# Rebuilding the last stage of a small Perceiver kernel: recurrence carries, group norm and MLP on one core

## The diff under test

The diff is cut to its core. Values, state and mask buffers keep their places. Forms for the recurrence are mixed and projected in another order, each signalled alone. The head sums and the power take 128x8 instead of 64x16. The blocks of U and P are written in five pieces. A carry is now 128x8: ACT copies it from PSUM, and DVE widens the carries to 128x128 blocks in two groups between its reads. Group norm subtracts the mean with one product by a centring matrix. The MLP's 64x512 tiles become 128x256, with the two halves of a row on two halves of the partitions, so their maxima are exchanged. The bias of the values is added where `oT` is copied. In the attention, the transposition of the row maxima and the saving of a pair's outputs stand at other places of the loop for odd and even pairs. The numbers of fillers change.

```diff
-        head_sum, head_inv, head_wide = take("mask", H, N), take("mask", H, N), take("mask", C, N)
+        head_sum, head_inv, head_wide = take("mask", H // 2), take("mask", H // 2), take("mask", N)
+        carry = take("mask", (SEGS - 1) * D).rearrange("p (c j) -> p c j", j=D)
...
-        am = take("values", 9, N)
+        am = take("values", 10)
         place["ctxT"] = 0
-        up_, den_, hint = [take("ctxT", INNER, N) for _ in range(3)]
+        up_, den_, hint = [take("ctxT", INNER // 2) for _ in range(3)]
...
+        SAVE_AT = [7, 5]
+        ORDER = "rkawb"
+        CARRY_GROUPS = [(0, 4), (4, 7)]
...
+            def head_power(k):
+                pool.wait_ge(once("head_var"), k)
+                pool.tensor_tensor(head_inv, head_sum, mhalf[:, 0:H // 2], ALU.pow).then_inc(once("head_pow"), 1)
+                pool.wait_ge(once("head_pow"), k)
+            head_power(1)
+            head_power(2)
...
-                        if c == BCH - 2 and p + 1 < PAIRS:
+                        if c == BCH - 2 and p + 1 < PAIRS and p % 2 == 0:
                             max_rows(L, p + 1)
                         if p + 1 == PAIRS and c >= 3:
                             combine(L, range(4 * (c - 3), min(4 * (c - 2), H - 2)))
                         k = BCH * p + c
                         if k and k % 2 == 0:
                             weigh(L, (k - 2, k - 1))
+                        if c == BCH - 2 and p + 1 < PAIRS and p % 2:
+                            max_rows(L, p + 1)
...
+                if turn == 3:
+                    turn_over(4)
                 pe.wait_ge(o_norm, turn)
                 nc.tensor.transpose(outb[1][:, 0:N], o[:, :], ident[0:N, 0:N]).then_inc(o_T, 1)
+                if turn == 3:
+                    turn_over(2)
...
+            turn_over(15)
             ln_transpose(4)
-            turn_over(9)
-            pe.wait_ge(once("mixed"), 1)
-            for i, name in enumerate(("W_r", "W_k", "W_v")):
-                mm(bank[0][:, 64 * i:64 * i + 64], W(name), mix[:, i, :], start=True, stop=True)
-            mm(bank[1][0:64, 0:64], W("wla"), mix[:, 3, :], start=True, stop=True)
-            mm(bank[1][0:64, 64:128], W("ala"), mix[:, 4, :], start=True, stop=True).then_inc(once("rwkv_proj"), 1)
+            turn_over(7)
+            for i, name in enumerate(("wla", "ala")):
+                pe.wait_ge(once("mixed"), i + 1)
+                mm((bank[1], wide[0])[i][0:64, 512 * i:512 * i + 64], W(name), mix[:, i, :],
+                   start=True, stop=True).then_inc(once("lora_in"), 1)
+            pe.wait_ge(once("mixed"), 3)
+            mm(wide[0][:, 0:64], W("W_k"), mix[:, 2, :], start=True, stop=True).then_inc(once("k_proj"), 1)
+            for i, name in ((0, "W_r"), (1, "W_v")):
+                pe.wait_ge(once("mixed"), i + 4)
+                last = mm(bank[0][:, 64 * i:64 * i + 64], W(name), mix[:, i + 3, :], start=True, stop=True)
+            last.then_inc(once("rv_proj"), 1)
...
+            def head_sums(k):
+                pe.wait_ge(once("squared"), k)
+                for half in range(2):
+                    last = mm(outb[0][64 * half:64 * half + 64, 0:8], tmpA, const("head")[:, 8 * half:8 * half + 8],
+                              start=True, stop=True)
+                last.then_inc(once("head_sums"), 1)
+            def over_rows(k):
+                pe.wait_ge(once("widened"), k)
+                for half in range(2):
+                    r = slice(64 * half, 64 * half + 64)
+                    last = mm(outb[0][r, 64:128], head_wide[r, :], ident[r, r], start=True, stop=True)
+                last.then_inc(once("over_rows"), 1)
+            head_sums(1)
...
+                    turn_over(8)
+                    over_rows(1)
                 pe.wait_ge(once("spread_" + name), 1)
                 i = "rwkab".index(name)
-                mm(along_bank(i), const("group"), diag[:, i, :], start=True, stop=True).then_inc(once("bc_" + name), 1)
-            pe.wait_ge(once("g_sig"), 1)
-            mm(outb[1][:, 64:128], W("glb"), gsig, start=True, stop=True).then_inc(once("g_out"), 1)
-            pe.wait_ge(once("rkk"), 1)
-            mm(outb[1][:, 128:192], const("group"), tmpB, start=True, stop=True).then_inc(once("bonus_sum"), 1)
+                mm(along_bank(i), const("group"), diag[:, i, :], start=True, stop=True).then_inc(once("along_mm"), 1)
...
+            def carry_input(c, stop=False):
+                pe.wait_ge(once("seg_inputs"), 1 + (c + 2) // 3)
+                return mm(carry_bank(c), bdU[:, c, :], const("eye8"), start=True, stop=stop)
             pe.wait_ge(once("along"), len(ORDER))
-            for c in range(1, 6):
-                mm(carry_bank(c), bdU[:, c, :], ident, start=True, stop=False)
+            carry_input(0, True).then_inc(once("carried"), 1)
+            turn_over(3)
+            carry_input(1)
             for c in range(1, SEGS - 1):
+                pe.wait_ge(once("seg_blocks"), (c + 2) // 3)
                 pe.wait_ge(once("carry"), c)
-                mm(carry_bank(c), bdP[:, c - 1, :], carryT[:, c - 1, :], start=False,
+                mm(carry_bank(c), bdP[:, c - 1, :], carry[:, c - 1, :], start=False,
                    stop=True).then_inc(once("carried"), 1)
-                if c == 1:
-                    mm(carry_bank(6), bdU[:, 6, :], ident, start=True, stop=False)
-                if c == 2:
-                    pe.wait_ge(once("reads_done"), 1)
-                if c >= 2:
-                    carried_reads(c - 1)
+                if c + 1 < SEGS - 1:
+                    carry_input(c + 1)
+                turn_over(1, outb[1][:, 256:512])
+            for k, (a, b) in enumerate(CARRY_GROUPS):
                 turn_over(2, outb[1][:, 256:512])
-            carried_reads(SEGS - 2)
-            pe.wait_ge(once("carry"), SEGS - 1)
-            carried_reads(SEGS - 1).then_inc(once("seg_out"), 1)
+                pe.wait_ge(once("carry_blocks"), k + 1)
+                for c in range(a, b):
+                    last = carried_reads(c + 1)
+            last.then_inc(once("seg_out"), 1)
+            turn_over(1)
...
+            mm(outb[1][:, 192:256], const("center"), oseq, start=True, stop=True).then_inc(once("gn_mean"), 1)
+            turn_over(4)
+            head_sums(2)
+            pe.wait_ge(once("rkk"), 1)
+            mm(bank[0][:, 0:64], const("group"), tmpB, start=True, stop=True).then_inc(once("bonus_sum"), 1)
+            pe.wait_ge(once("g_sig"), 1)
+            mm(bank[1][:, 0:64], W("glb"), gsig, start=True, stop=True).then_inc(once("g_out"), 1)
             turn_over(7)
+            over_rows(2)
+            turn_over(6)
...
+            for i in range(2):
+                for half in range(2):
+                    last = mm(bank[i][64 * half:64 * half + 64, 0:INNER // 2], xiT,
+                              wq[:, i, INNER // 2 * half:INNER // 2 * (half + 1)], start=True, stop=True)
+            last.then_inc(once("gate_up"), 1)
+            turn_over(36)
             pe.wait_ge(once("h_int"), 1)
-            for f in range(FT):
-                last = nc.tensor.transpose(outb[1][:, 64 * f:64 * f + 64], hint[:, 128 * f:128 * f + 128], ident[0:N, 0:N])
+            for f in range(FT // 2):
+                last = nc.tensor.transpose(outb[1][:, 128 * f:128 * f + 128], hint[:, 128 * f:128 * f + 128], ident)
             last.then_inc(once("h_intT"), 1)
...
+            for c in range(SEGS - 1):
+                act.wait_ge(once("carried"), c + 1)
+                A(carry[:, c, :], carry_bank(c), ACT.Copy).then_inc(once("carry"), 1)
             act.wait_ge(once("gate_scale"), 1)
             act.wait_ge(once("gate_up"), 1)
-            A(den_, bank[0][0:N, :], ACT.Exp, scale=am[:, 8:9]).then_inc(once("gate_exp"), 1)
+            A(den_, bank[0][:, 0:INNER // 2], ACT.Exp, scale=am[:, 8:9]).then_inc(once("gate_exp"), 1)
...
-                        if a == 5 and p >= 2:
+                        if p >= 2 and a == SAVE_AT[p % 2]:
...
-                if L == 1:
-                    last = V.scalar_tensor_tensor(out=o[:, :], in0=o[:, :], scalar=stat[:, 14:15], in1=row("bv1"),
-                                                  op0=ALU.add, op1=ALU.add)
-                else:
-                    last = V.tensor_tensor(o[:, :], o[:, :], row("bv0"), ALU.add)
-                last.then_inc(o_norm, 1)
-                copy_oT(2 * L + 1)
-            def copy_oT(turn):
-                dve.wait_ge(o_T, turn)
-                V.tensor_copy(oT[:, :], outb[1][:, 0:N]).then_inc(o_Tc, 1)
+                V.tensor_tensor(o3, heads[:, :, 0:8], rsum[:, :].unsqueeze(2).broadcast_to([N, H, D]),
+                                ALU.mult).then_inc(o_norm, 1)
+                dve.wait_ge(o_T, 2 * L + 1)
+                V.tensor_scalar(oT[:, :], outb[1][:, 0:N], col(f"bv{L}"), None, ALU.add).then_inc(o_Tc, 1)
...
-            for i, name in enumerate(("x_r", "x_k", "x_v", "x_w", "x_a")):
```

(163 more changed lines are left out.)

81 lines of the change are left out of this document (25 added, 56 removed).

## The program it belongs to

```python
def step(S, xs):                                  # 64 steps in a row; S is 8x8 for each head
    r_t, w_t, k_t, v_t, a_t, b_t = xs
    sa = einsum('bhij,bhj->bhi', S, a_t)
    S = S * exp(w_t)[:, :, None, :] + sa[..., None] * b_t[:, :, None, :] + v_t[..., None] * k_t[:, :, None, :]
    return (S, einsum('bhij,bhj->bhi', S, r_t))
...
# behind it: group norm over each head, a bonus term, a gate, and W_o
...
def _act_quant(x):
    scale = 127.0 / clip(max(abs(x), axis=-1), 1e-05)
    return clip(round(x * scale), -128.0, 127.0) / scale
...
gate = silu(_bitlinear(x, w_gate))                # 128 -> 512
up = _bitlinear(x, w_up)                          # 128 -> 512
return _bitlinear(gate * up, w_down)              # 512 -> 128
```

## Where the time went without the edit

| | us |
|---|---|
| time, median of 3 (lowest, highest) | 374.2 (370.28, 374.51) |
| the profiled execution, its own time | 375.04 |
| its span in the trace | 373.3 |
| busy: PE, DVE, ACT, POOL | 320.9, 245.9, 221.2, 83.3 |
| last pair of heads saved | 308.2 |
| first step of the recurrence starts | 325.9 |
| last step ends, blocks start | 337.0 |
| carries of the 7 segments, one by one (0.87 each), end | 347.0 |
| rows of the recurrence are whole | 347.9 |
| POOL's power of a 64x1 column | 0.56 |
| last PE product ahead of the last residual add | 370.6 |

### One profiled run, no edit

How to read it: one execution, slowest core, us unless ns; L and a number is a source line. 1 busy time by engine, 2 the same in 40 slices (tenths; PEclk the granted TensorE clock), 3 DMA queues, 4 the chain that set the end, 5 groups by cost and what they waited for, 6 DMA issues and landing times.

```text
span 373.3 us, 9756 instructions
## 1 busy us (share of the span) xinstructions
PE 320.9 (86%) x3911; PEld 231.7 (62%) x3913; DVE 245.9 (66%) x813; ACT 221.2 (59%) x324; POOL 83.3 (22%) x71
## 2 busy tenths in 40 slices
PE   2986988999999999988789799999999896876873
PEld 1445855777777777843468466776766684444662
DVE  5683188788788774445455887877878405897276
ACT  1545527778888888568453378898988980300000
POOL 3057553000000012970100792000001000300300
PEclk9995699999999999999999989999999999999898
DMA  6997497488443203224548524543630000000000
GB/s 218 379 370 225 133 246 166 109 299 182 86 111 84 61 4 89 76 76 135 179 146 192 109 58 96 109 108 83 133 76 2 2 2 2 1 1 2 0 2 4
DMA packets 18973, 40.60 MB, mean 109 GB/s; under 512 B 2608, under 2 KB 13872, under 8 KB 18800
## 3 DMA queue, kind: packets, MB, share of 16 engines
q1 hardware_dynamic: 18928, 39.98, 40.3%
HBM read 30.31 MB, written 9.67 MB: 107 GB/s over the span
## 4 chain that ended last, share of the span: by engine, by line
PE 56%; DVE 18%; issue 7%; ACT 4%; POOL 0%; DVEq 0%; POOLq 0%; ACTq 0%
PE outb L761 13%; PE bank L687 11%; PE wide L704 10%; DVE junk L1176 3%; PE wide L728 2%; PE wide L729 2%; PE wide L731 2%; ACT probs L1052 2%; PE wide L609 2%; PE wide L606 1%; PE outb L814 1%; PE wide L590 1%; DVE ctxT L1490 1%; PE wide L624 1%; DVE cmax L1176 1%
## 5 line engine op out<-in xcount | busy, mean ns | idle before, releaser
L1052 ACT ACTIVATE probs<-wide 128x896 f32<-128x896 f32 x112 | 101.8, 909 | 31.4 <-PE wide L704 30.4
L704 PE MATMUL wide<-qstack,keys 99*128 99x128 bf16 x784 | 99.8, 220 | 0.4 <-DVE qstack L1198 0.4
L687 PE MATMUL bank<-keys,qstack 96*128 96x448 bf16 x224 | 80.7, 360 | 6.3 <-DVE cmax L1176 5.3
L1176 DVE CUSTOM_DVE_ANT_0 junk<-bank,mask 128x448 bf16<-128x448 f32 x112 | 66.3, 623 | 18.6 <-PE bank L687 16.9
L1039 ACT ACTIVATE wide<-seed 128x512 f32<-128x512 f32 (+1 forms) x112 | 67.2, 601 | 12.7 <-PE wide L746 9.2
L704 PEld LDWEIGHTS wide<-qstack,keys 99*128 99x128 bf16 x784 | 66.5, 98 | 12.3 <-issue 1.9
L1176 DVE CUSTOM_DVE_ANT_0 junk<-bank,mask_hm 128x448 bf16<-128x448 f32 x112 | 64.4, 622 | 11.6 <-PE bank L687 11.2
L761 PE MATMUL outb<-probs,vpair 128*18 128x128 f32 x1568 | 59.6, 274 | 1.3 <-ACT probs L1052 1.2
L761 PEld LDWEIGHTS outb<-probs,vpair 128*18 128x18 f32 x1568 | 43.3, 97 | 7.9 <-ACT probs L1052 1.6
L521 POOL COPY vpair<-values 128x784 f32<-128x784 f32 x16 | 13.5, 843 | 148.2 <-PE outb L761 128.8
L687 PEld LDWEIGHTS bank<-keys,qstack 96*128 96x128 bf16 x224 | 21.7, 97 | 24.6 <-DVE cmax L1176 14.2
(11 more groups left out here) (289 smaller groups left out, 430.1 us busy)
## 6 DMA issues: line engine op xcount, KB each, us to landing
keys<-key_parts SPq DMA_DIRECT2D x14, 336.0 KB, 4.6
keys<-key_parts SPq DMA_DIRECT2D x16, 252.0 KB, 3.9
key_parts<-kparts SPq DMA_DIRECT2D x10, 336.0 KB, 2.7
keys<-key_parts SPq DMA_DIRECT2D x14, 224.0 KB, 4.9
ctxT<-in_ctxT SPq DMA_DIRECT2D x3, 896.0 KB, 8.8
key_parts<-keys SPq DMA_DIRECT2D x8, 336.0 KB, 5.0
keys<-key_parts SPq DMA_DIRECT2D x16, 168.0 KB, 3.9
w<-in_weights SPq DMA_DIRECT2D x1, 2504.0 KB, 13.0
```

Source lines behind the costliest of these rows:

```text
L687: mm(bank[a % 2][:, 0:AW], qstack[0:QK, p, :], keys[kb][0:QK, a * AW:(a + 1) * AW], start=True, stop=True).then_inc(a_scored, 1)
L704: return mm(wide[n % 2][:, 128 * i:128 * i + 128], keys[g % KEY_BUFS][0:QKM, t], qstack[0:QKM, p, :], start=start, stop=stop, skip_group_c ...
L1052: A(probs[n % PROB_BUFS][:, :], wide[n % 2][:, 0:BW], ACT.Exp).then_inc(exped, 1)
L1176: V.tensor_tensor_reduce(out=junk[:, a % 2, :], in0=bank[a % 2][:, 0:AW], in1=m[:, a * AW:(a + 1) * AW], scale=1.0, scalar=-3e38, op0=ALU. ...
```

## Expected

Behind the attention one dependency chain of short DVE, PE and ACT steps was taken to set the end. Terms 0.35 + 2.4 + 3.7 + 2.6 + 3.4 + 1.5 = 13.95 us gave 360.3 us, range 355.5 to 365.5.

## Timing with the edit

Change in run time: -3.7%.

| | before | after |
|---|---|---|
| median (lowest, highest), us | 374.36 (370.28, 374.82) | 359.61 (357.65, 361.06) |
| ratio, 95% interval | | 0.963 (0.954 to 0.971) |
| profiled execution, its own time; its span | 375.04; 373.3 | 358.79; 357.0 |
| busy PE, DVE, ACT, POOL | 320.9, 245.9, 221.2, 83.3 | 317.6, 243.0, 222.3, 80.7 |

A forecast was written before the change was run, and what follows sets the result against it.

The forecast's parts named there:

- Start of the last stage: From the attention's end to the first state update: bias add dropped 0.35 us, first update ending 2.4 us sooner.
- Carries: Seven carries behind the recurrence's steps: ACT copies them beside the reads, about 7.2 us instead of 10.9, 3.7 less.
- Group norm: Norm behind the recurrence: halved power 1.2 us, fillers ending 0.9 us late, centring product saves a step; 2.6 us.
- MLP: Tiles 128x256 instead of 64x512: reciprocal saves 1.7 of 3.36 us, other wide forms about 1.4; 3.4 us in all.
- Attention: Pair loops: half of PE's 10.6 us waits before row-maxima transposes move behind a weighing; 1.5 us, least certain term.
- The other side: Attention loops: moved saves and transposes stall PE 1 us in each of 14 pair changes, kernel ends at 375 us.

## Afterwards

### Why the total was right and its terms were not

The kernel went from 374.36 to 359.61 us. The main cause is the shorter chain of the last stage (recurrence, group norm and MLP): with it alone changed the kernel took 364.73 us against 373.68, 8.95 us less (ratio 0.976). The rest is the attention's pair loops: with the two loop positions alone changed (transposes of the row maxima later for odd pairs, saves of outputs later for even pairs) they were 4.4 us shorter in the trace, and the kernel took 368.49 us against 373.68. The forecast had 12.45 us for the first and 1.5 for the second. Two misses of opposite sign, about 3.5 us too much and 2.9 too little, met in a sum of 13.95 that looks exact. That the total came out is luck.

**Start of the last stage: 2.75 us forecast, 2.6 measured.** The forecast took off the bias add, a shorter power on POOL and forms that reach PE one by one. From the last save to the end of the recurrence's first step the two profiles have 19.12 and 16.53 us, both at full clock. POOL's power of 128x8 took 1.66 us (1.7 forecast), and the bias add of 0.35 us was gone.

**Carries: 3.7 forecast, 2.6 measured.** The forecast let ACT copy the seven carries beside DVE's reads, with 5.8 us of work left on DVE and 1.4 of waits. From the end of the steps to the rows of the recurrence it was 10.94 and then 8.37 us instead of 7.2. The move itself worked: ACT's carries ran beside DVE's blocks and reads, and DVE was busy without a gap until 332.8. What was under-sized is the end: all reads of carried states wait on PE until the last carry, then come eight products, two fillers and six products, and the last six ran at half clock, 1.09 us for six where the eight ahead of them took 0.93. With fillers and additions that is 2.3 us behind DVE's last block, where the forecast left 1.4 for all waits together. Where the clock fell earlier, with the last stage alone changed, the same part took 9.67 us.

**Group norm: 2.6 forecast, 0.6 measured (8.08 to 7.51 us). This is the largest miss of the last stage.** The forecast had 1.2 us from the halved power, 0.9 from fillers that ended behind what PE waited for, and the rest from the centring product. The power did save its 1.2 us. The 0.9 was read from 24 fillers that took 4.39 us before, as if that were their price. But the norm of before was itself partly at half clock. Windows of it (stretch; us; busy PE, PEld, DVE, ACT, POOL; granted clock; DMA share, GB/s):

```profile
350.00:352.00 2.00, 2.00 (x13) 1.38 (x12) 0.00 (x0) 0.00 (x0) 2.00 (x1) 0.54 0.00 0
352.00:354.00 2.00, 2.00 (x11) 1.32 (x10) 0.22 (x1) 0.00 (x0) 0.78 (x1) 0.60 0.00 0
```

In the three other profiles with the old norm the same 24 fillers took 5.23, 4.14 and 4.13 us, each with half clock in them. At the 0.11 us of a filler at full clock they would take 2.6 us, an estimate, and end ahead of the spread. So the 0.9 us was a price of the clock and not of the number of fillers, and the new norm, with 17 of them, paid it again. Every PE product of the norm ran at half clock in all four profiles with the new last stage, and so did the fillers, in the changed kernel: 7 took 1.49 us and 6 took 1.40. With these 13 taken out the norm took 6.37 us, 1.1 less; they do stand on the path. But the whole kernel stayed at 359.45 us: in its profile the half clock lasted into the MLP, which went from 11.81 to 13.27 us, with 22 fillers taking 4.81 us ahead of its first transpose. The products themselves cost the rest: the centring product took 0.69 us where the sum over a group had taken 0.45 at full clock, the output projection 0.63 against 0.45. What the new norm takes at full clock no run shows.

**MLP: 3.4 forecast, 2.8 measured (14.64 to 11.81 us, the layer norm included).** Tiles of 128x256 instead of 64x512 took the reciprocal from 3.36 to 1.76 us, as forecast. A short pass over 128x256 halves the columns, not the time: the product with the reciprocal went from 0.69 to 0.43. The smaller gains on transposes and products did not come: two transposes of 128x128 took 0.45 us where four of 64x128 had taken 0.47. The section "Why `tensor_reduce` can't reduce along partition axis" of "VectorE: DVE Perf Modes" in the Trainium skill says that every partition's lane works by itself along its columns, with no path between lanes. The trace agrees with the first: the reciprocal took 3.35 us on 64x512 and 1.75 on 128x256. It does not agree with the second as it stands: two DVE copies of 64x1 carried the maxima between the lower and the upper 64 partitions, and with the maximum of the two that was 0.5 us in all.

**Attention: 1.5 forecast, 4.4 measured. This step had the wrong wait.** The forecast saw one wait only, PE's 10.6 us ahead of the transposes of the row maxima, and priced both moves by it. That wait was halved, and on its own this was worth little, since 5.8 of the 10.6 us stand ahead of the first pair of each layer and the other 4.8 count PE's weight loads and its products for the same waits: with the transposes alone moved the loops were 0.95 us shorter and the kernel took 371.78 us against 373.68 (ratio 0.996). With the saves alone moved from piece 5 to 7 for even pairs the kernel took 369.69 us against 374.64 (ratio 0.989), with PE's 10.6 us of waiting unchanged. Its loops were 4.0 us shorter than in the profile of before, and 3.4 at like clock. The two add up to the 4.4. DVE stood 1.33 us at each such save, for PE to weigh the pair's last chunk, with maxima behind it whose scores were ready. Later in the queue the save waits 0.17 us. This gain could be read before the change: DVE's idle time at the copy to `outs` was 24.5 us, and it is 17.5 after. No term of the forecast read it.

**What else moved the total.** The two profiles differ by 16.3 us of span: 3.8 lie before the first pair loop, where the program is nearly the same, and the profile of before has the half clock from 29 to 43 us and that of after from 29 to 33 and 49 to 53. Between the loops 1.1 us go the other way, with half clock from 175 to 180 us in the profile of after; the kernel before with only the saves moved shows the same 52.8 us there beside half clock from 176 to 180. In the profile of before such a stretch lies in the second loop instead, which is why the loops differ by 5.0 us there and by 4.4 at like clock. And the last stage of before was profiled in a lucky placing: 62.5 us from the last save to the last residual add, where three further profiles with the old last stage have 64.2, each with more half clock in it. With the new one and all its fillers three profiles have 53.9, 54.1 and 55.2. So by the traces the new last stage is worth some 9.4 us on average, an estimate from these seven, and not the 8.6 of the first two.

**The other side.** The forecast feared that moved saves and transposes would stall PE by 1 us in each of 14 pair changes and give 375 us; 14 us on top of its own 360.3 would be 374.3. It did not happen: behind the first pair of each layer PE waited at most 0.2 us for the row maxima in the changed kernel, and each move alone made the loops shorter.

### What to carry to other kernels

Before pricing a moved instruction by the wait of the engine that it feeds, look also at the in-order queue that it stands in: a copy that waits 1.3 us with ready work behind it costs that work. Size a chain on PE at both of its clocks, and check what fillers do at the slower one, where they last twice as long and can end behind the operand that they bridge; taking them out is no clear gain either. When a forecast of a many-part change comes out right, check its terms: here one error of about 3.5 us and one of 2.9 cancelled. And before a filler's time is taken as a price, see which clock it ran at.

### What the runs showed of the hardware

TensorE's clock fell to half in the new last stage in all four profiles that have it, for 10 to 14 us, beginning in the carries or just behind them; in four profiles of the old last stage it was at half for 6 to 17 us between 300 us and the end, at differing places. In the changed kernel PE had been busy 5.72 of 6 us at granted clock 1.00 (2.4 GHz) ahead of it, more than half of its products 128x8; behind the fall the granted clock was 0.50 (1.2 GHz), and fillers went from 0.11 to 0.22 us each. Filling the recurrence's steps from 67 to 86% of PE's time did not move the fall. "TensorE: Matmul & The Clock Gate" of the Trainium skill, Part 1, says that the clock is throttled unless activity releases it and knows two states, 1.2 and 2.4 GHz. The two states are in this trace. That activity keeps the clock at the full one is not: here a PE that the profile shows busy 5.72 of 6 us lost it. Why it fell stays open; no run changed the products ahead of the fall.

POOL's power goes by the columns and not by the elements: 2.90 us for 64x16, 1.66 for 128x8, 0.55 for 64x1.
